# Half slabs in a three-stage pipeline, for a delta-rule attention between two feed-forward layers

### Which function is being tuned?

```python
x = x + 0.5 * ffn(layernorm(x))
x = x + attn(layernorm(x))
x = x + 0.5 * ffn(layernorm(x))

def ffn(x):                       # 256 -> 1024 -> 1024 -> 1024 -> 256, ternary weights
    h = silu(x @ w1.T * w1_s) * (x @ w2.T * w2_s)
    h = gelu(h @ h1.T * h1_s)
    h = gelu(h @ h2.T * h2_s)
    return h @ w3.T * w3_s

def attn(x):                      # 16 heads of 16
    q, k, v, beta_pre = split((layernorm(x) * ln_g + ln_b) @ w_qkvb + b_qkvb, 4)
    beta = sigmoid(beta_pre); k = k / max(norm(k), 1e-6)
    for t in range(1024):         # state S is 16 x 16 for each batch and head
        S = S + outer(beta[t] * (v[t] - S @ k[t]), k[t])
        o[t] = S @ q[t]
    return x + o @ w_out + b_out
```

### Which lines change?

The unit of the recurrence becomes half a slab (64 steps, 256 columns of X, four chunks): 16 parts, worked in 18 frames of 88 ticks. In frame f, part f is solved (four chunks, 22 ticks apart), part f+1 gets its norm and projections and then its k.k products, and part f-1 gets its q.k products and its output projection. The feed-forward slots are dealt out between the ticks by `FRAME_AT`, which sets how many fall in each frame. A chunk is solved two steps at a time: eight pairs of instructions, each on two rows; to make that possible the odd rows of NK have the even row before them eliminated once (`take_kk`, two more instructions for seven of its rows). Only the q.k products are split in f16 high and low parts, all k.k products are f32. The first and the last feed-forward call are cut into two calls of 256 columns each. Three pieces of weights are in flight while loading. The key norm takes one f32 matmul, a root, a reciprocal and one fused min and multiply. The columns are laid out by chunk. The diff, cut to its core:

```diff
--- before.py
+++ after.py
...
-KK = [(t, t) for t in range(1, C)]
-QK = [(t, t + 1) for t in range(C)]
-KK_AT = [HRUNS * t * (t - 1) // 2 for t in range(C + 1)]
-DOTS = HALVES * (len(KK) + len(QK))
-DOT_KK = [h * len(KK) for h in range(HALVES)]
-DOT_QK = [HALVES * len(KK) + h * len(QK) for h in range(HALVES)]
-SPLITS = DOT_QK[1] - DOT_KK[1]
+STEPS = C // 2
+NK_AT = [HRUNS * 2 * m * (m + 1) for m in range(STEPS + 1)]
 PAIR_BUFFERS, HALF_BUFFERS = 4, 3
+HALF = N // HALVES
+PARTS = HALVES * SLABS
...
+CALLS = []
+for _which, _s, _h in [(1, 0, 0), (1, 0, 1), (1, 1, None), (1, 2, None), (1, 3, None), (2, 0, None), (2, 1, None), (1, 4, None),
+                       (2, 2, None), (1, 5, None), (2, 3, None), (1, 6, None), (1, 7, None), (2, 4, None), (2, 5, None),
+                       (2, 6, None), (2, 7, 0), (2, 7, 1)]:
+    _n = len(CALLS)
+    _cols = slice(0, N) if _h is None else slice(_h * HALF, (_h + 1) * HALF)
+    CALLS.append(Call(_n, _n % 2 * 2, _which, _s, _cols, 2 if _h is None else 1))
...
+TICKS, PITCH = 88, 22
+FRAMES = range(-1, PARTS + 1)
+FRAME_AT = [0, 96, 256, 390, 524, 658, 804, 963, 1134, 1310, 1486, 1662, 1838, 1986, 2110, 2241, 2370, 2512, 2640]
+FIRST_TICK = 4
+STREAM = [(c, k) for c in CALLS[1:-1] for k in range(SLOTS)]
+SLOT_AT = [sum(c.weight for c in CALLS[1:-1][:i]) * SLOTS + c.weight * k for i, c in enumerate(CALLS[1:-1]) for k in range(SLOTS)]
...
-E_PROJ = [2, 3, 4, 5, 8, 9, 10, 11]
-E_NORM, E_KROOT = 7, 10
-E_RETR = [14] + [29 + 16 * c for c in range(CH - 1)]
-E_STATE = [E_RETR[0] + 13] + [e + 14 for e in E_RETR[1:]]
-E_OUT = 160
...
-FFN_ORDER = [(1, 0), (1, 1), (1, 2), (1, 3), (2, 0), (2, 1), (1, 4), (2, 2), (1, 5), (2, 3), (1, 6), (1, 7), (2, 4), (2, 5), (2, 6), (2, 7)]
...
-BOUNDS = [0, 154, 308, 458, 616, 774, 924, 1078, 1232]
...
+E_RETR = [0, 22, 44, 66]
+E_STATE = [13, 35, 56, 81]
+E_PROJ = {K_: 41, Q_: 43, V_: 46, B_: 51}
+E_NORM = 45
+E_OUT = 50
+E_QK = [1, 4, 6, 10, 12, 14, 17, 19, 23, 28, 30, 34, 36, 38, 41, 43]
+E_KK = dict(enumerate((54, 56, 59, 61, 63, 65, 68, 70, 72, 75, 77, 79, 81, 83, 85), 1))
...
+def ffn_ln(at):
+
+    return dict(sum=at, mean=at + 1, center=at + 2, square=at + 3, sq_sum=at + 5, var=at + 9, root=at + 10,
+                recip0=at + 10, recip1=at + 11, recip2=at + 12, recip3=at + 13, norm=at + 18, apply=at + 19, low=at + 19)
+
+
+LN_ATT = dict(sum=4, mean=9, center=15, square=16, sq_sum=18, var=22, root=23, recip=36, norm=37, y_recip=38, apply=38, low=39)
...
-            def project(s, i):
-                j, use = PROJ[i], U_PROJ[i]
-                which, g = divmod(j, KT_IN)
-                cols = slice(g * N, (g + 1) * N)
-                ps = att_bank[use % ATT_BANKS][:, :]
-                dest = (KQ[:, 1, cols], k_raw[:, cols], V[:, cols], beta[:, cols])[which]
-                act.wait_ge(att_filled, s * ATT_U + (use + 1))
-                if which == 1:
-                    act.activation(k_sq[:, cols], ps, ACT.Square, bias=p("b_qkvb", j))
-                act.activation(dest, ps, ACT.Sigmoid if which == 3 else ACT.Identity, bias=p("b_qkvb", j)).then_inc(att_read_s, 1)
...
+            def project(w, which):
+                h = w % HALVES
+                act.wait_ge(att_filled, U["proj", w, which] + 1)
+                if which == K_ and w >= HALVES:
+
+                    act.wait_ge(pairs_made, SPLIT["qk", w - HALVES, C - 1] + 1)
+                for g in range(KT_IN):
+                    j = which * KT_IN + g
+                    ps = by_chunk(bank_of("proj", w, which)[:, g * HALF:(g + 1) * HALF])
+                    dest = tile_of((KQ[:, 1, :], KQ[:, 0, :], V[:, :], beta[:, :])[which], h, g)
+                    if which == K_:
+                        act.activation(tile_of(k_sq[:, :], 0, g), ps, ACT.Square, bias=p("b_qkvb", j))
+                    done = act.activation(dest, ps, ACT.Sigmoid if which == B_ else ACT.Identity, bias=p("b_qkvb", j))
+                done.then_inc(att_read_s, 1)
...
-                sp.dma_start(stage[:, a:a + W_PIECE], w[:, i * W_PIECE:(i + 1) * W_PIECE]).then_inc(w_staged, 16)
-                sp.wait_ge(w_staged, 16 * (i + 1))
-
-            sp.dma_start(par_sb[:, :], par).then_inc(par_loaded, 16)
-            load(0, 0)
-
-            sp.wait_ge(x_loaded, 16)
+                sp.dma_start(stage[:, a:a + W_PIECE], w[:, i * W_PIECE:(i + 1) * W_PIECE]).then_inc(w_staged[i % W_STAGES], 16)
...
-            def take_dots(s, q):
-                of_q, h, t, w = dot(q)
-                ps = packed(use(s, U_DOT[q])[:, 0:HRUNS * w], w)
-                if not of_q:
-
-                    nc.vector.tensor_tensor(packed(NK[:, h, KK_AT[t]:KK_AT[t + 1]], w), ps,
-                                            half(beta[:, :], h)[:, :, :, t:t + 1].to_broadcast([P, GP, 2 * HCH, w]),
-                                            ALU.mult).then_inc(att_read_v, 1)
-                    return
...
+            def take_kk(dot):
+                _, w, t = dot
+                h = w % HALVES
+                m, odd = divmod(t, 2)
+                rows = nk_rows(m, h)
+                dve.wait_ge(att_filled, U[dot] + 1)
+                if t == 1:
+                    if w < HALVES:
+                        dve.wait_ge(units_set, HALVES * STEPS * 3)
+
+                    dve.wait_ge(att_read_s, READ["proj", w, B_])
+                ps = packed(bank_of(*dot)[:, 0:HRUNS * t], t)
+                if odd and m:
+
+                    elim = packed(qk_u[:, 0, 0:HRUNS * 2 * m], 2 * m)
+                    n = (w * (STEPS - 1) + m - 1) * 2
+                    dve.wait_ge(att_read_v, READ["kk", w, t - 1])
+                    nc.vector.tensor_tensor(elim, rows[:, 0, :, 0:2 * m], ps[:, :, 2 * m:t].to_broadcast([P, HRUNS, 2 * m]), ALU.mult).then_inc(row_mixed, 1)
+                    dve.wait_ge(row_mixed, n + 1)
+                    nc.vector.tensor_tensor(ps[:, :, 0:2 * m], ps[:, :, 0:2 * m], elim, ALU.add).then_inc(row_mixed, 1)
+                    dve.wait_ge(row_mixed, n + 2)
+                nc.vector.tensor_tensor(rows[:, odd, :, 0:t], ps, half(beta[:, :], h)[:, :, t:t + 1].to_broadcast([P, HRUNS, t]),
+                                        ALU.mult).then_inc(att_read_v, 1)
...
-                    step(nc.vector.tensor_tensor(four(terms[:, t, :, 1:t + 1]), nk_row(t, c), u_view[:, :, :, 0:t], ALU.mult))
-                    step(nc.vector.tensor_reduce(u_view[:, :, :, t], four(terms[:, t, :, 0:t + 1]), AX.X, ALU.add))
...
+            def solve(w, c, m):
+                i = w * HCH + c
+                n = 2 * m + 2
+                rows = nk_rows(m, w % HALVES)[:, :, c * GB:(c + 1) * GB, :]
+                known = u_view[:, :, 0:n].unsqueeze(1)
+                part = terms[:, m % 2, 0:2 * GB * n].rearrange("p (v g w) -> p v g w", v=2, g=GB)
+                if m == 0:
+                    dve.wait_ge(resid_taken, i + 1)
                     if c == 0:
-                        take_dots(s, DOT_KK[0] + t - 1)
-                        dve.wait_ge(att_read_v, s * AV + reads("V", U_DOT[DOT_KK[0] + t - 1]))
-                    last_step()
-                    step(nc.vector.tensor_tensor(four(terms[:, t, :, 1:t + 1]), nk_row(t, c), u_view[:, :, :, 0:t], ALU.mult))
-                    last_step()
-                    step(nc.vector.tensor_reduce(u_view[:, :, :, t], four(terms[:, t, :, 0:t + 1]), AX.X, ALU.add))
-                    if job and t in SOLVE_LN:
-                        ln_recip(job, SOLVE_LN[t])
-                    if call and t == 11:
-                        ffn_out(call)
-                    if dots and t in TAKE_STEPS:
-                        take_dots(s, dots.pop(0))
-                last_step()
-                nc.vector.transpose(Uz[:, :, :, :].rearrange("p g b w -> p (g b w)"), u_ps).then_inc(u_ready, 1)
-                for q in dots:
-                    take_dots(s, q)
-                beside("d")
-                dve.wait_ge(dstate_ready, s * CH + (c + 1))
+                        dve.wait_ge(att_read_v, READ["kk", w, C - 1])
+                else:
+                    dve.wait_ge(solve_step, (i * STEPS + m) * 2)
+                nc.vector.tensor_tensor(part, rows, known.to_broadcast([P, 2, GB, n]), ALU.mult).then_inc(solve_step, 1)
+                dve.wait_ge(solve_step, (i * STEPS + m) * 2 + 1)
+                nc.vector.tensor_reduce(u_view[:, :, 2 * m:n].rearrange("p g v -> p v g"), part, AX.X, ALU.add).then_inc(solve_step, 1)
...
+            def dots(dot):
+                pe.wait_ge(pairs_ready, DOT[dot] + 1)
+                n = HRUNS * width(dot)
+                ps = att_use(*dot)
+                if dot in SPLIT:
+                    i = SPLIT[dot]
+                    nc.tensor.matmul(ps[:, 0:n], head_ones16[:, :], pair(pairs_hi, i, dot), start=True, stop=False)
+                    nc.tensor.matmul(ps[:, 0:n], head_ones16[:, :], pair(pairs_lo, i, dot), start=False, stop=True).then_inc(att_filled, 1)
                     return
-                ones = head_ones if dot(q)[0] else head_minus
```

(188 more changed lines are left out.)

736 lines of the change are left out of this document (309 added, 427 removed).

### What does the profiler show before the change?

The page is one execution under the profiler, slowest core; times in us unless marked ns, Lnnn a source line. Parts: engine busy times, 40 slices in busy tenths (PEclk is TensorE's granted clock), DMA queues, the critical chain, the costliest instruction groups (busy, mean ns, idle before and its releaser), DMA issues.

```text
span 1981.7 us, 25760 instructions
## 1 busy us (share of the span) xinstructions
PE 1819.0 (92%) x8610; PEld 937.6 (47%) x8610; DVE 1205.6 (61%) x3351; ACT 961.0 (48%) x1742; POOL 1208.8 (61%) x1348
## 2 busy tenths in 40 slices
PE   5999989999899999999999989999999898999979
PEld 2445444545445544554445544455445453555424
DVE  4227767567747675567746677577747674676510
ACT  4464553464554634456454463464454544455252
POOL 5465685385836767467637585486736766467452
PEclk9999989999999989999999999999999999999989
DMA  6200000000000000000000000000000000000000
GB/s 199 104 1 1 1 1 1 1 1 1 1 1 11 12 0 22 1 1 1 1 22 1 1 1 1 22 1 1 1 1 1 1 1 12 1 12 0 1 11 11
DMA packets 4450, 22.90 MB, mean 12 GB/s; under 512 B 608, under 2 KB 608, under 8 KB 2784
## 3 DMA queue, kind: packets, MB, share of 16 engines
q1 hardware_dynamic: 4320, 21.26, 3.1%
HBM read 17.06 MB, written 4.19 MB: 11 GB/s over the span
## 4 chain that ended last, share of the span: by engine, by line
PE 56%; DVE 18%; POOL 17%; ACT 4%; issue 4%; DMA 0%; DVEq 0%; SPq 0%; ACTq 0%; POOLq 0%
PE ffn_bank L1021 32%; POOL hid_lo L541 5%; POOL hid L550 5%; PE att_bank L1042 5%; PE att_bank L1064 5%; DVE state_bank L862 4%; PE att_bank L1054 4%; DVE terms L860 4%; PE ffn_bank L1004 3%; PE state_bank L1072 3%; POOL pairs L573 3%; DVE roots L757 2%; DVE O_in L818 2%; POOL pairs_lo L580 2%; PE att_bank L1081 1%
## 5 line engine op out<-in xcount | busy, mean ns | idle before, releaser
L1021 PE MATMUL ffn_bank<-hid_hi,w_sb 128*128 128x512 f16 x2304 | 885.5, 384 | 22.4 <-POOL hid_lo L541 14.7
L1021 PE MATMUL ffn_bank<-hid_lo,w_sb 128*128 128x512 f16 x2304 | 885.3, 384 | 0.0
L541 POOL TENSOR_TENSOR hid_lo<-hid,hid_hi 128x512 f16<-128x512 f32 x384 | 442.6, 1167 | 370.8 <-ACT hid_hi L633 370.8
L573 POOL TENSOR_TENSOR pairs<-KQ 128x32 f32<-128x32 f32 (+14 forms) x496 | 323.6, 669 | 144.9 <-PE att_bank L1054 78.3
L1021 PEld LDWEIGHTS ffn_bank<-hid_hi,w_sb 128*128 128x128 f16 x2304 | 236.6, 103 | 284.1 <-issue 35.6
L1021 PEld LDWEIGHTS ffn_bank<-hid_lo,w_sb 128*128 128x128 f16 x2304 | 227.8, 99 | 265.3 <-issue 50.7
L662 ACT ACTIVATE hid<-ffn_bank,par_sb 128x512 f32<-128x512 f32 x256 | 161.9, 683 | 289.2 <-PE ffn_bank L1021 288.7
L633 ACT CAST hid_hi<-hid 128x512 f16<-128x512 f32 x384 | 224.2, 620 | 90.7 <-POOL hid L550 90.4
L580 POOL TENSOR_TENSOR pairs_lo<-pairs,pairs_hi 128x32 f16<-128x32 f32 (+15 forms) x248 | 170.5, 690 | 126.5 <-ACT pairs_hi L695 126.1
L862 DVE TENSOR_REDUCE state_bank<-terms 128x8 f32<-128x16 f32 (+14 forms) x960 | 226.8, 236 | 33.0
L1004 PE MATMUL ffn_bank<-xn_hi,w_sb 128*128 128x512 f16 x512 | 198.0, 387 | 34.4 <-POOL xn_lo L527 18.5
(11 more groups left out here) (90 smaller groups left out, 2021.2 us busy)
## 6 DMA issues: line engine op xcount, KB each, us to landing
NK<-in_w SPq DMA_DIRECT2D x11, 1024.0 KB, 4.8
X<-in_x SPq DMA_DIRECT2D x8, 512.0 KB, 3.7
out<-X SPq DMA_DIRECT2D x8, 512.0 KB, 2.6
wqkvb_sb<-in_wqkvb SPq DMA_DIRECT2D x1, 1024.0 KB, 4.9
wout_sb<-in_wout SPq DMA_DIRECT2D x1, 256.0 KB, 5.2
par_sb<-in_par SPq DMA_DIRECT2D x1, 24.0 KB, 1.6
```

The costliest lines, as they stand in the source:

```text
L541: pool.tensor_tensor(hid_lo[layer % 2][:, m, :], hid[:, u % 3, :], hid_hi[layer % 2][:, m, :], ALU.subtract).then_inc(hid_lo_ready, 1)
L573: pool.tensor_tensor(packed(pair(pairs, q), w), later, half(KQ[:, 0, :], h)[:, :, :, 0:w], ALU.mult).then_inc(pairs_made if is_split(q) el ...
L1021: mm = nc.tensor.matmul(ffn_ps(off, j), weight(name, kk, 2 * pair + i), v[:, kk, :], start=kk == 0 and part == 0, stop=kk == KT_FF - 1 and ...
```

### What were the times without the change?

| | us |
|---|---|
| median of 3 runs | 1983.08 (1981.37 to 1983.69) |
| profiled execution, its own time | 1983.42 |
| its span in the trace | 1981.7 |
| TensorE busy | 1819.0 (92%) |
| GpSimd busy | 1208.8 (61%) |
| VectorE busy | 1205.6 (61%) |
| ScalarE busy | 961.0 (48%) |
| mean granted TensorE clock | 0.977 |

### Did it help?

Change in run time: -3.6%.

The changed kernel takes 1912.86 us (1910.3 to 1913.35, four runs) against 1983.38 us before: a ratio of 0.9642, 95% interval 0.9627 to 0.9657. That is 70.5 us less. The profiled execution spans 1910.6 us.

What follows compares the result with a forecast made beforehand. The prediction took TensorE to bound the kernel, busy 1819 of 1982 us. It summed 1983 - 77 (middle) - 12 (head) - 7 (tail) + 16 (half calls) = 1903 us, between 1862 and 1950.

Steps and rivals of the forecast that it cites:

- That TensorE's idle time is what can be won: Whole kernel: TensorE is busy 1819 of 1982 us, no other engine above 61%; a new order can win its idle time.
- Middle, minus 77 us: Between 160 and 1860 us: TensorE's 117 us of idle time were to fall to about 40 us.
- The room of 22 ticks a chunk: In the solve's schedule: each chunk has 22 ticks, 13 between retrieval and update, given in support of the middle's gain.
- Head, minus 12 us: Before 160 us: weight load no longer waiting for each piece and a first call half as wide were to save 12 us.
- Tail, minus 7 us: After 1860 us: the last call alone is half, its norm done beside other work, to save 7 us.
- Half calls, plus 16 us: Four half feed-forward calls: 1408 matmuls of 256 columns at an estimated 120 ns were to add 16 us.
- The rival, fixed ticks that fit badly: Frame schedule: 8 us of waiting in each of 16 parts, 128 us, giving 2031 us; slower was given 0.09.

### Why the time came out close, and which steps failed

The forecast was 1903 us, within 1862 to 1950, as 1983 - 77 (idle time in the middle) - 12 (head) - 7 (tail) + 16 (cost of the half calls). 1912.9 us were measured. The direction and the main mechanism hold, but that the sum came close is luck, because errors in its terms cancelled. It took 96 us of idle time away and 41.7 us went; and it made TensorE's own work 16 us longer, which became 29.4 us shorter. The first error is 54 us too little, the second 45 us too much.

**The main cause.** The largest part of the gain is the two-step solve: 8 pairs of VectorE instructions a chunk, 4.8 us, instead of 15 pairs, 6.8 us, with 95 us of elimination moved ahead of the chain through the state. TensorE's wait for the end of the solve fell from 43.9 to 2.2 us. With single steps put back, and all else as changed, the kernel took 1960.3 us, so 47.4 of the 70.5 us are lost; with its transpose placed better and its updates later it took 1948.3 us, still 35.4 us behind. The old order seems to gain less from a shorter solve: with seven of the 15 steps left out it took 1956.4 us, 27 us less (22 to 43 by the interval). Solve and order probably help each other, so the rest of the change is worth 23 us with the long solve (1983.4 - 1960.3) and, roughly, 43 us with a short one (1956.4 - 1912.9). The prediction counted only the solve's own instructions; with what VectorE's order puts between the steps, and the waits, a chunk's solve takes 12.0 us in the kernel before, 10.6 us in the new order with single steps, and 8.9 us in the changed kernel. 13.0 us of the gain is the split of the last feed-forward call: left whole, the kernel took 1925.9 us. How the remainder divides among the work done a frame ahead, the split of the first call and the single key norm was not tried.

**That TensorE's idle time is what can be won: right, but not the whole story.** Idle time fell by 41.7 us. Between 20.0 us (by TensorE's busy time at the lower clock, 73.7 and 33.7 us) and 24.6 us (by the mean over the span) more came from the granted clock, a term that the prediction did not have: its mean rose from 0.977 to 0.989, so less of the time passes at 1.2 instead of 2.4 GHz. The single-step kernel, with 31 us more idle time than the changed one, has a clock of 0.983. The Trainium skill, TensorE: Matmul & The Clock Gate, section "What's actually happening", says that the clock is gated to half by default and that activity releases it. The trace agrees about the activity: each of the 14 falls of the clock during the work of the kernel before comes in or right behind waits of TensorE, six of them waits of 2.4 to 4.6 us for the end of the solve. The changed kernel has 9 falls, none behind such a wait. The sum of idle time alone doesn't set the clock, though (last section).

**Middle, minus 77 us: mis-sized.** The idle time there fell from 116.9 to 86.1 us, by 31 us; 40 us had been expected to be left. The wait that was named, for the end of the solve, did go, from 43.9 to 2.2 us. What was missed is that the rest does not go along: the wait for the low parts of the split products rose from 19.3 us to 31.8 us, for about as many of them (256 and 248), and the wait for the hidden layers' input from 21.9 to 27.7 us; no step of the prediction looked at either. The granted clock of the stretch rose from 0.98 to 0.99, which closed part of the difference.

**The room of 22 ticks a chunk, given as a reason: not what helps.** With the chunks 16 ticks apart, as in the kernel before, and nothing else changed, the kernel took 1907.9 us, no slower.

**Head, minus 12 us: wrong.** The first 160 us have 26.4 us of idle time, before 27.4. The weights do arrive sooner (from 60 to 80 us the DMA engines are busy for a share of 0.37 before, and 0.00 after), and the first 60 us have 3.7 us less idle time (20.2 instead of 24.0), but the next 100 us have 2.7 us more. With the load put back to one piece at a time the kernel took 1915.4 us, 2.6 us more, which the intervals don't tell from nothing. One wait of 9.8 us for the low part of the first norm's result has gone, and one of 6.3 us for the weights as VectorE casts them has come.

**Tail, minus 7 us: right in kind, too small.** The idle time there fell by 9.9 us. With the last feed-forward call left whole the kernel took 13.0 us more: in the profiled execution 5.5 us of idle time in the tail, 4.7 in the middle, and 3.3 us of busy time.

**Half calls, plus 16 us: wrong.** The four half calls were to run at 120 ns a matmul, an estimate with no row behind it. 184 matmuls of 256 columns ran in a window of 20 us, 109 ns each, half of the 217 ns for 512 columns, with TensorE busy all the time, so the weight loads were hidden there. The Trainium skill, TensorE: Matmul & The Clock Gate, section "Wait — 56ns, not 53.3ns?", puts the pace at the columns over 2.4 GHz plus about 2.5 ns, an estimate of 109 ns here, and the trace agrees.

**The rival, fixed ticks that fit badly: real, though not in this kernel.** It was 8 us of waiting in each of 16 parts, and would have given 2031 us. The same order with single steps and the updates two to four ticks later took 2000.3 us, slower than the kernel before, with 43.7 us of waits for Uz: the transpose stood behind 8 us of norm and q.k work on VectorE. Moving that one instruction back behind the solve brought it to 1948.3 us.

### What carries over to other kernels?

Where engines run fixed orders around a recurrence, shorten what the loop-carried chain holds, even when the total work of its engine stays the same: here VectorE was 61% busy before and after. Place the instruction that hands on the result directly behind the chain, and move independent work behind it, not the hand-over along with its consumer. Beside TensorE's idle time, compare its mean granted clock: here it was 20 to 25 of 71 us.

### What did the runs show of the hardware?

The clock came back along with fewer gaps, 20 to 25 us for 41.7 us of idle time won, though the ratio is not fixed. With half of the steps left out in the old order TensorE's idle time fell from 162.7 to 138.2 us (1954.3 - 1816.1), but the mean granted clock was 0.974, no better than before, and the clock fell 17 times instead of 14. Where the gaps lie may matter and not only their sum; no run tests that by itself. The clock also differs between executions of one kernel, and the time with it: this kernel took 1956.0 to 1957.7 us three times at 0.974, and 1943.6 us once at 0.981. The kernel before took between 1980.0 us at 0.981 and 1995.2 us at 0.974.

What a fall costs can be read behind one wait of 4.59 us for the end of the solve, in the kernel before: matmuls of 512 columns, which start 0.22 us apart ahead of it, start 0.43 us apart behind it.

```profile
281.13 0.38 PE L1021 MATMUL ffn_bank<-hid_hi,w_sb 128*128 128x512 f16 x1
281.35 0.38 PE L1021 MATMUL ffn_bank<-hid_lo,w_sb 128*128 128x512 f16 x1
286.31 1.94 PE L1072 MATMUL state_bank<-Uz,Kz 128*128 128x64 f32 x8 [4.59 <-DVE Uz L870]
288.05 0.63 PE L1021 MATMUL ffn_bank<-hid_hi,w_sb 128*128 128x512 f16 x1
288.47 0.63 PE L1021 MATMUL ffn_bank<-hid_lo,w_sb 128*128 128x512 f16 x1
288.90 0.63 PE L1021 MATMUL ffn_bank<-hid_hi,w_sb 128*128 128x512 f16 x1
```

Also unexpected: matmuls of 256 columns in f16, each with its own weight load, ran at 109 ns each in the stretch from 40 to 60 us, so they lost nothing there against 512 columns.
